# Second layer of a two-layer shifted-window transformer: v becomes the stationary operand, and the output is normalised after a transpose on VectorE

## What was changed

In the second layer, v is laid out so that three heads' columns (each 8 channels and the one) lie next to each other with zeros in the blocks of the other half of the partitions, and these 27 columns are the weights; the turned probabilities, 49 columns, are streamed. Twelve heads give four groups, and each group writes to its own 32 partitions of PSUM; two matmuls accumulate in each. The output comes out with channels on the partitions. VectorE transposes it in 32x32 blocks to tokens (`turn_to_tokens`), takes the reciprocals of the sums into PSUM, multiplies and transposes back (`normalise1`). TensorE's `o_turn` and ScalarE's `o_out` are gone for this layer, and so is the PSUM use `oT1`. The projection's weights are placed in 128 rows to match. Scores of the second layer are called with both places at once. The eps of each layer norm is stored beside the variance, and a sum over both replaces the addition of a constant; the variance of the third norm is formed from three terms in the same way.

```diff
+GROUP, SLOTS = 32, 3
+GROUP_ROWS = SLOTS * (HD[1] + 1)
+BLOCKS = -(-ST // GROUP)
+SLOT_STEP = 4 * (HD[1] + 1)
+WINDOW_COLS = NH[1] // 2 * SLOT_STEP
...
-        vM = [sb(f"vM{L}", [PT, 8, 2, NH[L] // 2, HD[L] + 1]) for L in (0, 1)]
+        vM = [sb("vM0", [PT, 8, 2, NH[0] // 2, HD[0] + 1]), sb("vM1", [PT, 2 * PAIRS, WINDOW_COLS])]
...
+                        else:
+                            at = r * PAIRS * WINDOW_COLS
+                            sp.dma_start(free(vM[1][there, h, 0:1], (2 * WINDOW_COLS, PAIRS), (1, WINDOW_COLS)),
+                                         free(vA[1][here, at:at + 1], (WINDOW_COLS, PAIRS), (1, WINDOW_COLS))).then_inc(s_vm[1], 16)
...
-            def attend(x, L, u):
...
-                for p in range(pairs):
-                    for n in range(heads // 2):
-                        i = head // 2 + n
-                        col = (first + p) * VCOLS[L] + i * width
-                        for h in (0, 1):
-                            mm = pe.matmul(g[HALF[h]:HALF[h] + TOK, col:col + width],
-                                           probsT[:, unit_buffer(L, u), p * heads // 2 + n, h, :],
-                                           vM[L][:, 2 * (first + p) + h, :, i, :], start=True, stop=True, skip_group_check=True)
...
+            def attend1(x, half):
...
+                pe.wait_ge(s_pe[1], x.count(UNITS[1], 3 * half + 3))
+                g = ps[bank_of["o1"]]
+                for p in range(2):
+                    pair = 2 * half + p
+                    for h in (0, 1):
+                        t = pair * PT + h * TOK
+                        for second in (0, 1):
+                            for group in range(4):
+                                j = 3 * (group // 2) + group % 2 + second
+                                col = (HD[1] + 1) * (12 * (group // 2) + ((0, 2), (5, 7))[group % 2][second])
+                                mm = pe.matmul(g[GROUP * group:GROUP * group + GROUP_ROWS, t:t + TOK],
+                                               vM[1][:, 2 * pair + h, col:col + GROUP_ROWS],
+                                               probsT[:, unit_buffer(1, 3 * half + j // 2), 2 * p + j % 2, h, :],
+                                               start=second == 0, stop=second == 1, skip_group_check=True)
+                mm.then_inc(s_pv[1], 3)
...
-                attend(s4, 1, 0)
-                attend(s4, 1, 1)
-                attend(s4, 1, 2)
+                attend1(s4, 0)
...
-                attend(s4, 1, 3)
-                attend(s4, 1, 4)
-                attend(s4, 1, 5)
+                attend1(s4, 1)
...
-                o_turn(s4, 1)
...
-                o_out(s4, 1)
...
-                dve.tensor_scalar(var_eps[n][:, :], free(mv[n][:, 0, 1:2], (2, PAIRS)), EPS, None, ALU.add)\
-                   .then_inc(s_var[n], 1)
+                dve.tensor_reduce(var_eps[n][:, :], mv[n][:, :, 1:3], AX.X, ALU.add).then_inc(s_var[n], 1)
...
+            def turn_to_tokens(x):
+                if x.exists(ns):
+                    dve.wait_ge(s_pv[1], x.count(UNITS[1], UNITS[1]))
+                    if x.back().exists(ns):
+                        dve.wait_ge(s_on[1], x.back().count(1, 1))
+                    dve.transpose(o_tokens[:, :, :].rearrange("p b r -> p (b r)"), ps[bank_of["o1"]][:, 0:BLOCKS * GROUP]).then_inc(s_o_tokens, 1)
+                    dve.wait_ge(s_o_tokens, x.count(1, 1))
+                    dve.reciprocal(rden1.rearrange("p (b s) -> p b s", s=SLOTS), free(o_tokens[:, 0, HD[1]:HD[1] + 1], (GROUP, BLOCKS), (HD[1] + 1, SLOTS)))\
+                       .then_inc(s_rd[1], 1)
+
+            def normalise1(x):
+                if x.exists(ns):
+                    dve.wait_ge(s_rd[1], x.count(1, 1))
...
+                    heads = ((GROUP, BLOCKS), (HD[1] + 1, SLOTS), (1, HD[1] + 1))
+                    dve.tensor_tensor(free(o_scaled[:, 0, 0:1], *heads), free(o_tokens[:, 0, 0:1], *heads),
+                                      free(rden1, (SLOTS, BLOCKS), (1, SLOTS), (0, HD[1] + 1)), ALU.mult).then_inc(s_on[1], 1)
...
+                    dve.transpose(oT[1][:, :], o_scaled[:, :, :].rearrange("p b r -> p (b r)")).then_inc(s_oe[1], 1)
...
-                normalise(s5, 1)
+                turn_to_tokens(s5)
                 low_part_qk(s4, 1)
                 row_max(s2, 0, 1)
...
                 low_part(s3, 0)
+                normalise1(s5)
                 stats(s0, "A0")
                 residual(s5, 1)
```

More of the change, by code:

```diff
@@ L45 @@
 VCOLS = tuple(n * (d + 1) for n, d in zip(NH, HD))
+GROUP, SLOTS = 32, 3
+OROWS = (C + 1, 128)
+GROUP_ROWS = SLOTS * (HD[1] + 1)
+BLOCKS = -(-ST // GROUP)
+SLOT_STEP = 4 * (HD[1] + 1)
+WINDOW_COLS = NH[1] // 2 * SLOT_STEP
+VSIDE = (0, PAIRS * WINDOW_COLS + HD[1] + 1)
 VARIANTS = (2, 4)
@@ L77, in _regions, with slot_row @@
     return np.repeat(r, WS), np.tile(r, WS)
+def slot_row(head):
+    return GROUP * (head // SLOTS) + (HD[1] + 1) * (head % SLOTS)
 def shape_constants():
@@ L148, in swin_program @@
         wqk_low = [sb(f"wqk_low{L}", [C + 1, 2 * QK[L]], f32r) for L in (0, 1)]
-        wproj = [sb(f"wproj{L}", [C + 1, C + PAD]) for L in (0, 1)]
+        wproj = [sb(f"wproj{L}", [OROWS[L], C + PAD]) for L in (0, 1)]
         wfc1 = [sb(f"wfc1_{L}", [C, HID]) for L in (0, 1)]
@@ L174, in swin_program @@
         bn = {n: sb("bn" + n, [PT, PAIRS, 6]) for n in LN}
-        mv = {n: sb("mv" + n, [PT, PAIRS, 2]) for n in LN}
+        mv = {n: sb("mv" + n, [PT, PAIRS, 3]) for n in LN}
         var_eps = {n: sb("var_eps" + n, [PT, PAIRS]) for n in LN}
@@ L191, in swin_program @@
         kM = [sb(f"kM{L}", [QK[L], VARIANTS[L], ST]) for L in (0, 1)]
-        vA = [sb(f"vA{L}", [PT, PAIRS, VCOLS[L]]) for L in (0, 1)]
-        vM = [sb(f"vM{L}", [PT, 8, 2, NH[L] // 2, HD[L] + 1]) for L in (0, 1)]
+        vA = [sb("vA0", [PT, PAIRS * VCOLS[0]]), sb("vA1", [PT, 2 * PAIRS * WINDOW_COLS])]
+        vM = [sb("vM0", [PT, 8, 2, NH[0] // 2, HD[0] + 1]), sb("vM1", [PT, 2 * PAIRS, WINDOW_COLS])]
         negmax = sb("negmax", [SP, NUNIT, 8])
@@ L199, in swin_program @@
         probsT = sb("probsT", [PT, NUNIT, 4, 2, TOK])
-        rden = [sb(f"rden{L}", [SP, PAIRS * NH[L]]) for L in (0, 1)]
-        o_norm = [sb(f"o_norm{L}", [SP, PAIRS, C]) for L in (0, 1)]
-        oT = [sb(f"oT{L}", [C + 1, ST]) for L in (0, 1)]
+        rden0 = sb("rden0", [SP, PAIRS * NH[0]])
+        o_norm = sb("o_norm", [SP, PAIRS, C])
+        o_tokens = sb("o_tokens", [128, BLOCKS, GROUP])
+        o_scaled = sb("o_scaled", [128, BLOCKS, GROUP])
+        oT = [sb("oT0", [C + 1, ST]), sb("oT1", [128, BLOCKS * GROUP])]
         hid = [sb(f"hid{L}", [128, HCH, ST]) for L in (0, 1)]
@@ L205, in swin_program @@
         hid_ss = sb("hid_ss", [128, ST])
-        st3 = sb("st3", [PT, PAIRS, 2])
+        st3 = sb("st3", [PT, PAIRS])
+        var3_terms = sb("var3_terms", [PT, PAIRS, 3])
         var3 = sb("var3", [PT, PAIRS])
@@ L262, in swin_program @@
         s_on = pairsem("s_on")
-        s_ot, s_oe = pairsem("s_ot"), pairsem("s_oe")
+        s_ot, s_oe = sem("s_ot"), pairsem("s_oe")
+        s_o_tokens = sem("s_o_tokens")
         s_pj = pairsem("s_pj")
@@ L550, in v @@
                     for p in range(PAIRS):
-                        mm = pe.matmul(g[0:PT, p * C:(p + 1) * C], xnT[L][:, p * PT:(p + 1) * PT], wqkv[L][:, 2 * QK[L]:QKVCOLS[L]],
+                        if L == 0:
+                            to = g[0:PT, p * C:(p + 1) * C]
+                        else:
+                            to = free(g[0:PT, p * C // 2:p * C // 2 + 1], (PAIRS * C // 2, 2), (1, C // 2))
+                        mm = pe.matmul(to, xnT[L][:, p * PT:(p + 1) * PT], wqkv[L][:, 2 * QK[L]:QKVCOLS[L]],
                                        start=(p == 0), stop=(p == PAIRS - 1), skip_group_check=True)
@@ L599, in attend @@
                         pe.wait_ge(s_filler, 2)
-                    pe.wait_ge(s_vm[L], x.count(64, 64))
-                    if free_from := bank_free(x, f"o{L}"):
+                    pe.wait_ge(s_vm[0], x.count(64, 64))
+                    if free_from := bank_free(x, "o0"):
                         pe.wait_ge(*free_from)
-                first, pairs, head, heads = unit_place(L, u)
-                width = 2 * (HD[L] + 1)
-                g = ps[bank_of[f"o{L}"]]
+                first, pairs, head, heads = unit_place(0, u)
+                width = 2 * (HD[0] + 1)
+                g = ps[bank_of["o0"]]
                 for p in range(pairs):
@@ L608, in attend @@
                         i = head // 2 + n
-                        col = (first + p) * VCOLS[L] + i * width
+                        col = (first + p) * VCOLS[0] + i * width
                         for h in (0, 1):
                             mm = pe.matmul(g[HALF[h]:HALF[h] + TOK, col:col + width],
-                                           probsT[:, unit_buffer(L, u), p * heads // 2 + n, h, :],
```

(113 more changed lines are left out.)

29 lines of the change are left out of this document (17 added, 12 removed), and 2 rows, old and new, of the table BANKS.

## What the kernel has to compute

```python
xn = _ln(x, norm1_w, norm1_b)                     # (x - m) * rsqrt(v + 1e-05) * w + b
sx = jnp.roll(xn, (-3, -3), axis=(1, 2))
xw = ...                                          # windows: (B * nW, 49, 96)
qkv = (xw @ qkv_w + qkv_b).reshape(B * nW, N, 3, NH, hd).transpose(2, 0, 3, 1, 4)
q, k, v = (qkv[0] * scale, qkv[1], qkv[2])
attn = jnp.einsum('whnd,whmd->whnm', q, k) + bias[None]
...
attn = jax.nn.softmax(attn, axis=-1)
out = jnp.einsum('whnm,whmd->whnd', attn, v).transpose(0, 2, 1, 3).reshape(B * nW, N, C)
out = out @ proj_w + proj_b
...
x = shortcut + x
h = _ln(x, norm2_w, norm2_b)
h = jax.nn.gelu(h @ mlp_w1 + mlp_b1, approximate=False) @ mlp_w2 + mlp_b2
return x + h
```

## Where the time went without the edit

| | |
|---|---|
| time, median of 3 runs | 850.05 us (848.54 to 850.58) |
| span of the profiled execution (slowest core) | 847.5 us |
| TensorE (PE) busy | 835.0 us, 99% |
| its weight loads (PEld) busy | 748.1 us, 88% |
| VectorE (DVE) busy | 675.7 us, 80% |
| GpSimd (POOL) busy | 697.5 us, 82% |
| ScalarE (ACT) busy | 632.1 us, 75% |
| granted TensorE clock, per core | 0.998 to 1.000 |
| DMA, mean | 41 GB/s, 15% of the 16 engines |

### Profiler output for the unedited kernel

The page is one execution under the profiler, slowest core; times in us unless marked ns, Lnnn a source line. Parts: engine busy times, 40 slices in busy tenths (PEclk is TensorE's granted clock), DMA queues, the critical chain, the costliest instruction groups (busy, mean ns, idle before and its releaser), DMA issues.

```text
span 847.5 us, 35919 instructions; the slowest of 8 cores (842.5 to 847.5 us)
## 1 busy us (share of the span) xinstructions
PE 835.0 (99%) x13459; PEld 748.1 (88%) x13459; DVE 675.7 (80%) x2433; ACT 632.1 (75%) x1292; POOL 697.5 (82%) x804
## 2 busy tenths in 40 slices
PE   9999999999999999999999999999999999999998
PEld 5568899999999999999989999998999999988866
DVE  5648888888898888888878888898888889877752
ACT  3456777888877787887777888777788887777654
POOL 6467989898888988888888888888888888878841
PEclk9999999999999999999999999999999999999999
DMA  4101111111111111111111111111111111111000
GB/s 114 28 26 34 39 47 41 39 38 41 41 43 49 40 46 38 38 40 41 47 45 43 40 35 41 41 44 49 40 40 40 40 40 34 41 41 32 24 24 16
DMA packets 69762, 34.37 MB, mean 41 GB/s; under 512 B 55830, under 2 KB 69272, under 8 KB 69592
## 3 DMA queue, kind: packets, MB, share of 16 engines
q1 hardware_dynamic: 69592, 32.07, 15.2%
HBM read 6.36 MB, written 4.82 MB: 13 GB/s over the span
## 4 chain that ended last, share of the span: by engine, by line
PE 93%; DMA 1%; issue 1%; DVE 1%; SPq 1%; POOL 1%; ACT 0%; DVEq 0%; POOLq 0%
PE ps L491 21%; PE ps L678 15%; PE ps L611 12%; PE ps L574 9%; PE ps L508 6%; PE ps L511 6%; PE ps L509 6%; PE ps L551 6%; PE ps L642 5%; PE ps L486 4%; PE ps L690 2%; DMA kM<-kT 1%; SPq L392 1%; PE ps L448 1%; PE ps L428 0%
## 5 line engine op out<-in xcount | busy, mean ns | idle before, releaser
L1268 POOL TENSOR_TENSOR shifted<-shifted,negmax 113x392 f32<-113x392 f32 x256 | 211.0, 841 | 39.3 <-DVE negmax L1064 36.5
L835 ACT ACTIVATE probs<-shifted 113x392 f32<-113x392 f32 x256 | 129.2, 523 | 76.3 <-POOL shifted L1268 76.3
L843 ACT ACTIVATE probsT<-ps 98x392 f32<-98x392 f32 x256 | 123.1, 496 | 60.1 <-PE ps L491 59.8
L1053 DVE TENSOR_TENSOR shifted<-ps,table 113x392 f32<-113x392 f32 x256 | 134.6, 556 | 30.0 <-PE ps L574 30.0
L491 PE MATMUL ps<-ident,probs 113*98 113x113 f32 x1024 | 138.2, 262 | 1.3 <-DVE shifted L1053 1.3
L1064 DVE TENSOR_REDUCE negmax<-shifted 113x8 f32<-113x392 f32 x256 | 135.5, 550 | 1.1
L611 PEld LDWEIGHTS ps<-vM,probsT 98*49 98x49 f32 x4096 | 101.8, 125 | 20.0 <-issue 9.4
L491 PEld LDWEIGHTS ps<-ident,probs 113*98 113x98 f32 x1024 | 102.3, 127 | 17.3 <-issue 8.9
L611 PE MATMUL ps<-vM,probsT 98*49 98x18 f32 (+1 forms) x4096 | 112.1, 201 | 1.4 <-ACT probsT L843 1.4
L864 ACT ACTIVATE hid<-ps,bfc 128x392 f32<-128x392 f32 x192 | 104.1, 588 | 2.7 <-PE ps L511 1.3
L1260 POOL TENSOR_TENSOR hid_sq<-hid 128x392 f32<-128x392 f32 x96 | 77.9, 839 | 25.6 <-ACT hid L864 25.4
(11 more groups left out here) (111 smaller groups left out, 1916.2 us busy)
## 6 DMA issues: line engine op xcount, KB each, us to landing
kM<-kT SPq DMA_DIRECT2D x64, 85.8 KB
vM<-vA SPq DMA_DIRECT2D x128, 41.3 KB
vM<-vA SPq DMA_DIRECT2D x128, 38.3 KB
x_in<-in_x SPq DMA_DIRECT2D x32, 147.0 KB
kM<-kT SPq DMA_DIRECT2D x128, 36.8 KB
out_y<-y_out SPq DMA_DIRECT2D x32, 147.0 KB
tab<-in_tab SPq DMA_DIRECT2D x1, 392.0 KB, 4.9
par<-in_par SPq DMA_DIRECT2D x2, 152.5 KB, 5.8
```

The costliest lines, as they stand in the source:

```text
L835: act.activation(probs[:, buf, :], shifted[0:SP, buf, :], ACT.Exp).then_inc(s_ex[L], 1)
L843: act.activation(probsT[:, unit_buffer(L, u), :, :, :], free(ps[bank_of[f"T{L}{u}"]][0:PT, 0:1], (SP, 4), (64, 2), (1, TOK)), ACT.Copy).th ...
L1053: dve.tensor_tensor(shifted[0:SP, unit_buffer(L, u), :], ps[bank_of[f"sc{L}{u}"]][0:SP, 0:UNIT_COLS], table_of(x, L, u), ALU.add).then_inc ...
L1268: pool.tensor_tensor(s, s, free(negmax[:, buf, 0:1], (1, 8), (0, TOK)), ALU.add).then_inc(s_sh[L], 1)
```

## On the chip

Run time went up by 1.6%.

The changed kernel takes 864.5 us (median of 4 runs, 857.5 to 868.0) against 850.3 us before: a ratio of 1.016, 95% interval 1.012 to 1.019. That is 14 us slower, close to the 865 us forecast. The traces show that this total came from terms other than those of the forecast. Now and then the cores of a die run at a lower granted clock, whatever the kernel, and such executions are left out of the times here.

A forecast was written before the change was run, and what follows sets the result against it. TensorE was taken to bound the kernel; +0.8 (stage), -0.32 (turn) and +0.2 us (wait) a strip gave +0.4 to +0.7 us, 13 to 22 us in 32 strips. Forecast 865 us, range 842 to 877; slower 0.70.

The forecast's parts named there:

- The limit: Whole kernel: TensorE sets the time, with 93% of the chain that ended last and about 24.4 us a strip.
- The price of the stage: Second layer's probabilities-times-v on TensorE: 128 instructions for 96, at 25 ns each 3.2 us, 0.8 us more a strip.
- strongest way to the other side: Same stage: 27 weight columns load in about 15 ns, stage 1.9 us, kernel about 832 us; chance of faster 0.22.
- The v transfers: Transfers of the second layer's v: they grow fourfold in bytes and stay off the path; no time added.
- The turn leaving TensorE: Turn of the second layer's normalised output: it leaves TensorE and gives back 0.32 us a strip.
- The wait for the third unit: Start of the stage's first half: it waits for a third unit of turned probabilities, 0.1 to 0.3 us more.
- VectorE: Before the projection: two more transposes, roughly 1 us a strip, fall into slack although VectorE is 80% busy.
- sums of the variances: Layer norms: with a stored eps these sums keep their number of operations; no time added.
- full sum: Per strip +0.8 - 0.32 + 0.2, about +0.7 us at most; in 32 strips 22 us, the upper end.

## Afterwards

### Why the number held and the reasons did not

The main cause of the slower kernel is the transfer of the second layer's v. The new layout copies 864 bytes a row and window where 216 were copied, most of them zeros: 662 KB a strip for 165 KB. TensorE wants them 7.4 us after v is ready, as it did before without a wait; now it starts 7.7 to 9.5 us after, and behind waits of 2.1 us its granted clock falls to between 0.50 and 0.60 as well. With the copies cut to a quarter and all else kept, the changed kernel took 837.4 us in place of 864.5 us, faster than the 850.2 us of the kernel before; with half of them, 836.0 us; and with fourfold copies alone the kernel before took 918.0 us.

- **The limit was named rightly, for before.** TensorE set the time with 93% of the chain of work that ended last. The forecast took for granted that it would after the change. It kept 47%; transfers (19 of 20% that of v) and their issuing took 38%.
- **The price of the stage was the first wrong step.** The forecast read 25 ns as a price per instruction, because 50 streamed columns cost 27 ns and 18 cost 25 ns, and made the stage 0.8 us a strip longer. It got 0.75 us shorter (two halves of 0.83 us for two of 1.21 us). The two old forms shared something that the comparison could not see: both load 49 weight columns. With 27 columns in the old kernel an instruction took 16.0 ns. With 27 columns, 49 streamed and only two column positions it took 23.6 ns, with four positions 13.0 ns. The figures fit a price that is the largest of several terms, of which the change lowered two together, the weights' and that of the streams; this is read off these forms and no others were run. The forecast had this as its strongest way to the other side (15 ns an instruction), and that way was what TensorE did. The Trainium skill, page "TensorE: Matmul & The Clock Gate", section "LDWEIGHTS (loading the stationary operand)", puts a weight load at its columns divided by 1.2 GHz. As an estimate from that page, 22 columns fewer are 18.3 ns on one position and 9.2 ns if two positions overlap fully; the 9.2 ns measured agrees with the second, though no run tested that overlap by itself. The same page, section "Back-to-back issue gap", gives an issue floor of about 25 ns for matmuls of up to 64 columns. Counted per instruction of the profile, the 16.0 and 13.0 ns measured here lie below it, and the measurement decides; counted per float32 matmul, which is two such instructions, they are 32.0 and 26.0 ns and lie above it.
- **The v transfers were the second wrong step.** The forecast saw the fourfold bytes and wrote that they stay off the path. It gave them no deadline. The mean share of the DMA engines, 15% before, was 21% after the change and still looked idle; what counted was a burst of up to 9.5 us into a gap of 7.4 us.
- **What a wait costs was missing.** A wait of 2.1 us was followed by a granted clock of 0.81, then 0.50, and the next stages took 5.04 us where they take 3.4 us. Four of the 30 waits of the profiled core were of that length, and three of 1.1 to 1.5 us were followed by 1.00. Of the 21.1 us between that execution and the one with a quarter of the bytes, 10.0 us were idle time of TensorE and 11.1 us the same instructions at the lower clock. Means hide this: the granted clock was 0.988 over the core's span.
- **The turn leaving TensorE** was priced at 0.32 us back. The instructions did go, but with a quarter of the bytes only 0.08 us of it showed in the stretch up to the projection. The other 0.24 us went to a wait of 0.33 us for VectorE's low part of the normalised input, which the kernel before does not have.
- **The wait for the third unit** was forecast at 0.1 to 0.3 us, more on top of the stage. It cost 0.36 us a strip with a quarter of the bytes, so it was real and slightly undersized.
- **VectorE** was put off the path. That held for its new work: two transposes of about 0.6 us each came in, and with a quarter of the bytes the second of them ended at 514.61 us where the projection that reads it started at 515.68. It did not hold for the 0.24 us above. And the sums of the variances were taken as neutral, and alone they made the kernel 2 us faster (848.0 us).

Put together for a strip with a quarter of the bytes: the stage -0.75, the third unit +0.36, the turn -0.08, which is about -0.47 us and matches 24.38 to 23.94 us; in 32 strips 14 to 15 us, for 12.7 us measured. The whole copies add 27 us to that and make +14 us. The forecast had +0.8, +0.2 and -0.32 us a strip and no transfer term. (Without the wait that is +0.48 us and 15 us in 32 strips, where it wrote +0.4 and 13.) In 32 strips it put the stage 50 us too high; the transfer it left out is worth 27 us, and the turn and the third unit together cost 13 us more than it said. That leaves its full sum (22 us) some 8 to 10 us too high, and 865 us stood near the low end of its 13 to 22 us. The agreement is one of errors that cancel.

What stays open: the split into waiting and clock is that of one execution of 857.5 us, and those of 864 to 868 us were not profiled. Why four transfers of 662 KB together take up to 9.5 us when the 16 DMA engines are on the mean only half busy in that stretch (0.46 to 0.48), and why some strips wait 0.3 us and others 2.1 us, was not tried. Issuing the four takes 4.1 us of it, as it does with a quarter of the bytes. That VectorE's low part alone holds back the 0.24 us is read from the trace and was not tested.

### What to carry to other kernels

Judge a larger transfer by its deadline, from the end of the producer to the start of the consumer, and not by the mean load of the DMA engines; here a first doubling of the bytes was free because they still came in time, and the second cost waits and, behind the longest of them, TensorE's clock as well. A flat price per instruction over two sizes says only that this size does not set it: look for what the two forms have in common, here the weight columns, before carrying the price to a third form. When a forecast's total comes out right, compare its terms all the same; here they point at a repair, fewer zeros copied, which was not built.

### What the runs showed of the hardware that was not expected

- The instructions of small float32 matmuls (two each) can follow each other at 13.0 ns on the mean, with 27 weight columns, 49 streamed and four column positions in turn; at 16.0 ns with 27 weight columns, 18 streamed and two positions; 23.6 ns with 27, 49 and two; 25.2 ns with 49, 18 and two.
- Some small operations of VectorE end when one of GpSimd does, long after their usual 0.16 us. Timeline of the kernel before, a stretch from 508.5 and one from 515 us:

```profile
507.66 1.64 POOL L1268 TENSOR_TENSOR shifted<-shifted,negmax 113x392 f32<-113x392 f32 x2
508.57 0.75 DVE L1110 SCALAR_TENSOR_TENSOR var<-st 98x4 f32<-98x4 f32 x1
...
515.09 0.83 POOL L1240 TENSOR_TENSOR xnA<-x_in,rstdA 98x384 f32<-98x384 f32 x1
515.31 0.63 DVE L1012 TENSOR_SCALAR var_epsA<-mvA 98x4 f32<-98x4 f32 x1
```

Both end within 0.02 us of the GpSimd operation (509.32 and 509.30; 515.94 and 515.92). The Trainium skill, page "GPSIMD Engine Reference", section "1. Specifications", says that GpSimd shares its SBUF interfaces with VectorE, with contention from VectorE operations in a two-port mode or with two SBUF inputs. The trace agrees for the third variance's product: it read two operands in SBUF and took 739 ns on the mean, and with one of them in PSUM it took 161 ns. The additions of a constant read one operand in SBUF and took 237 and 389 ns, where the reduction in their place took 161 ns; that they ran in a two-port mode is not shown.
